# Preparing the next image in pieces inside the attention supertiles

### What is the reference?

```python
# tokens: shifted copies of x (left, right, top, bottom), a 1x1 conv, 2x2 patches, a linear layer
x_cat = jnp.concatenate([x, x_l, x_r, x_t, x_b], axis=1)
out = jnp.einsum('bchw,oc->bohw', x_cat, conv_w) + conv_b[None, :, None, None]
h = patches_2x2(out) @ lin_w.T + lin_b                  # 4 x 3136 x 128
h = jnp.concatenate([h, txt], axis=1)                   # 4 x 3264 x 128
# attention over all 3264 tokens of an image, 8 heads of 16
y = layernorm(h)
Q, K, V = (einsum('bsd,hde->bhse', y, W) + b for W, b in ((Wq, bq), (Wk, bk), (Wv, bv)))
h = h + concat_heads(softmax(Q @ K.T / 4) @ V) @ Wo + bo
# product keys: 8 heads, top 8 of 128 in each half, top 8 of the 64 sums: 64 rows of a table per token
y = layernorm(h)
s, idx = top_k(einsum('nhcf,hcef->nhce', y @ Wq_ffn.T + bq_ffn, keys), 8)
best_s, best_pos = top_k(s[:, :, 0, :, None] + s[:, :, 1, None, :], 8)
v = gelu(einsum('nd,nhkd->nhk', y, w_down[indices])) * softmax(best_s)
h = h + einsum('nhk,nhkd->nd', v, w_up[indices])
```

### What does the change do?

Only the first image still has a `build`. The tokens, keys and values of the images after it are prepared in pieces of four rows of patches (224 tokens) within the supertiles of the image before: two pieces in two of its supertiles, one in each other from the third or first on; the text is one more unit. The jobs of a piece (convolution, rows, columns, keys, values) take their turns in the same three PSUM banks as the row chunks, all are evicted by VectorE, and VectorE also normalizes the piece. The results go to DRAM. In the last supertile of an image the keys and values of the next one are loaded head by head, as soon as the old image's head is done; those of the last heads are loaded in the first supertile after it. The columns that a supertile projects its queries from are loaded from DRAM too. The row chunks of the next image's first heads are issued in the last supertile of the image before, as within an image. Tiles of the first build move into the space of the gather ring.

```diff
+PR = 4
+PTOK = PR * NP
+PT = PTOK // 2
+NPIECE = NP // PR
+LATE_FROM = (NPIECE - 2) * PTOK
+START2 = {0: (("conv", "a"), ("cols", "t")), 1: (("rows", "a"), ("keys", "t")), 2: (("values", "t", 0), ("cols", "a")),
+          3: (("keys", "a"), ("conv", "b")), 4: (("values", "a", 0), ("values", "a", 1), ("rows", "b")),
+          5: (("cols", "b"),), 6: (("keys", "b"),), 7: (("values", "b", 0), ("values", "b", 1))}
+ONE = {0: (("conv", "a"),), 1: (("rows", "a"),), 3: (("cols", "a"),), 4: (("keys", "a"),),
+       7: (("values", "a", 0), ("values", "a", 1))}
+LAST = {0: (("conv", "a"),), 1: (("rows", "a"), ("conv", "b")), 2: (("cols", "a"), ("rows", "b")), 3: (("keys", "a"),),
+        4: (("values", "a", 0), ("values", "a", 1), ("cols", "b")), 5: (("keys", "b"),),
+        6: (("values", "b", 0), ("values", "b", 1))}
...
-            with eng.Fori(1, B) as b:
-                build(b)
-                supertile(b * SUP, 0, True, True, True, False, True)
...
+            supertile(SUP - 1, 0, SUP - 1, True, True, True, True, True, LAST, NPIECE - 2, NPIECE - 1, IMAGE_JOBS - 12)
+            with eng.Fori(1, B - 1) as b:
+                supertile(b * SUP, b, 0, True, True, True, True, True, FIRST, 0, b * IMAGE_UNITS, b * IMAGE_JOBS)
+                with eng.Fori(1, SUP - 1) as s:
+                    supertile(b * SUP + s, b, s, True, True, True, True, True, ONE, s, b * IMAGE_UNITS + s + 1,
+                              b * IMAGE_JOBS + 6 * s + 3)
...
 # SyncE
+                def load_keys(m, image, h, lo, hi):
+                    sp.wait_ge(x_ready, m * PER_X + (h + 1) * XCH)
+                    settled(sp)
+                    for r in range(NPART):
+                        sp.dma_start(kst[r * E:(r + 1) * E, h, lo:hi],
+                                     kp_dram[h * E:(h + 1) * E, KPART[r], bass.ds(image * NPAD + lo, hi - lo)]).then_inc(keys_in[h], 16)
+                def load_values(m, image, h, t0, t1):
+                    sp.wait_ge(pv_done, m * PER_W + (h + 1) * WCH)
+                    settled(sp)
+                    rows = v_dram[bass.ds(image * NPAD + t0 * P, (t1 - t0) * P), h * E:(h + 1) * E]
+                    sp.dma_start(vh[:, h, t0:t1, 0:E], rows.rearrange("(t p) e -> p t e", p=P)).then_inc(values_in[h], 16)
...
+                    if swap and h:
+                        load_keys(g, b + 1, h - 1, 0, LATE_FROM)
+                        if h == H - 2:
+                            sp.wait_ge(parts_stored, (n + 2) * 16)
+                            settled(sp)
+                            for i in range(H - 2):
+                                load_late(g, b + 1, i)
...
 # VectorE
+                def norm_unit(slot):
...
+                    for t in range(nt):
+                        last = dve.bn_stats(st[0:m, t, :], prow[0:m, t, :])
+                    unstep(last)
+                    settled(dve)
+                    for t in range(nt):
+                        last = dve.bn_aggr(mv[0:m, t, :], st[0:m, t, :])
+                    unstep(last)
+                    rsqrt(nt, unstep)
+                    for t in range(nt):
+                        last = dve.tensor_scalar(pxrow[0:m, t, :], prow[0:m, t, :], mv[0:m, t, 0:1], ln[0:m, 3, t:t + 1],
+                                                 ALU.subtract, ALU.mult)
+                    last.then_inc(unit_normed, 1)
+                def job(kind, slot, part=0):
+                    at, turn = order.job(kind, slot, part)
+                    m, w = (P, P) if slot == "t" else (PT, PTOK)
+                    dve.wait_ge(r_ready, at + 1)
+                    settled(dve)
+                    if kind == "conv":
+                        dve.tensor_scalar(pt[:, :], ROWS[turn][:, 0:PTOK], cols[:, 2:3], None, ALU.add).then_inc(r_free, 1)
+                    elif kind == "rows":
+                        dve.tensor_copy(prow[0:PT, :, :].rearrange("p t d -> p (t d)"), ROWS[turn][0:PT, 0:2 * D]).then_inc(r_free, 1)
+                    elif kind == "cols":
+                        dve.tensor_copy(pxt[:, 0:w], ROWS[turn][:, 0:w]).then_inc(r_free, 1)
+                    elif kind == "keys":
+                        dve.tensor_scalar(pkey[:, 0:w], ROWS[turn][:, 0:w], cols[:, 1:2], None, ALU.add).then_inc(r_free, 1)
+                        split(pkey[:, 0:w], pparts, w, usstep).then_inc(unit_split, 1)
+                    else:
+                        dve.tensor_copy(pval[0:m, part, :], ROWS[turn][0:m, 0:D]).then_inc(r_free, 1)
...
+                        if p == 3 and h in norms:
+                            norm_unit(norms[h])
+                        if p == 9:
+                            for todo in plan.get(h, ()):
+                                job(*todo)
...
 # TensorE
+                def conv(slot, k0, k1):
+                    at, turn = order.job("conv", slot)
...
+                    for k in range(k0, k1):
...
+                        last = pe.matmul(ps[:, i0:i1, j0:j1], w_tap[:, k, :],
+                                         pslab[:, r0:r0 + 2 * (i1 - i0 - 1) + 1:2, c0:c0 + 2 * (j1 - j0 - 1) + 1:2],
+                                         start=(k == 0), stop=(k == len(TAP_ORDER) - 1))
...
+                        if h in plan and p in (8, 9):
+                            taps = len(TAP_ORDER) // 2 if plan[h][0][0] == "conv" else 0
+                            if p == 8 and taps:
+                                conv(plan[h][0][1], 0, taps)
+                            for todo in plan[h] if p == 9 else ():
+                                if todo[0] == "conv":
+                                    conv(todo[1], taps if todo is plan[h][0] else 0, len(TAP_ORDER))
+                                else:
+                                    job(*todo)
```

More of the change, by code:

```diff
@@ L88, with slots, jobs_of @@
 MAX_AT = 8
+PR = 4
[3 more added lines that the diff above has]
+LATE_FROM = (NPIECE - 2) * PTOK
+NONE = {}
+START1 = {3: (("conv", "a"),), 4: (("rows", "a"),), 5: (("cols", "a"),), 6: (("keys", "a"),),
+          7: (("values", "a", 0), ("values", "a", 1))}
+START2 = {0: (("conv", "a"), ("cols", "t")), 1: (("rows", "a"), ("keys", "t")), 2: (("values", "t", 0), ("cols", "a")),
+          3: (("keys", "a"), ("conv", "b")), 4: (("values", "a", 0), ("values", "a", 1), ("rows", "b")),
+          5: (("cols", "b"),), 6: (("keys", "b"),), 7: (("values", "b", 0), ("values", "b", 1))}
+FIRST = {0: (("conv", "a"), ("cols", "t")), 1: (("rows", "a"), ("keys", "t")), 2: (("values", "t", 0),), 3: (("cols", "a"),),
+         4: (("keys", "a"),), 7: (("values", "a", 0), ("values", "a", 1))}
+ONE = {0: (("conv", "a"),), 1: (("rows", "a"),), 3: (("cols", "a"),), 4: (("keys", "a"),),
+       7: (("values", "a", 0), ("values", "a", 1))}
+LAST = {0: (("conv", "a"),), 1: (("rows", "a"), ("conv", "b")), 2: (("cols", "a"), ("rows", "b")), 3: (("keys", "a"),),
+        4: (("values", "a", 0), ("values", "a", 1), ("cols", "b")), 5: (("keys", "b"),),
+        6: (("values", "b", 0), ("values", "b", 1))}
+def slots(plan):
+    return [s for s in "tab" if any(job[1] == s for jobs in plan.values() for job in jobs)]
+def jobs_of(plan):
+    return sum(len(jobs) for jobs in plan.values())
+JOBS = {"text": 3, "piece": 6}
+IMAGE_JOBS = JOBS["text"] + NPIECE * JOBS["piece"]
+assert IMAGE_JOBS % 3 == 0 and jobs_of(START1) + jobs_of(START2) + 9 * jobs_of(ONE) + jobs_of(LAST) == IMAGE_JOBS
+assert jobs_of(FIRST) + 11 * jobs_of(ONE) + jobs_of(LAST) == IMAGE_JOBS
+IMAGE_UNITS = NPIECE + 1
 SUB_HEADS = ((1, 2), (5, 6))
@@ L124, in weighed, with before, __init__, chunk @@
     return g * PER_W + n // XCH * WCH + n % XCH // 2 + 1
[L127 to L154, removed]
+def before(plan, h):
+    return 2 * NCH * h + 2 * sum(h > at + 1 for heads in SUB_HEADS for at in heads) + \
+        sum(len(jobs) for at, jobs in plan.items() if h > at + 1)
+class Order:
+    def __init__(self, g, plan, jobs, att=True):
+        self.g, self.plan, self.att = g, plan, att
+        self.base = 0 if zero(g) else g * PER_R - 8 + jobs
+    def chunk(self, h, i):
+        if zero(self.g):
+            return 2 * NCH * h + i, (2 * NCH * h + i) % 3
+        at = before(self.plan, h) + i
+        return self.base + at, (at - 8) % 3
+    def sub(self, a, c4):
+        if not self.att:
+            return self.base + 4 * a + c4, (4 * a + c4 - 8) % 3
+        return self.chunk(SUB_HEADS[a][c4 // 2] + 1, 2 * NCH + c4 % 2)
+    def job(self, kind, slot, part=0):
+        for at, jobs in self.plan.items():
+            for i, job in enumerate(jobs):
+                if job[:2] == (kind, slot) and (len(job) < 3 or job[2] == part):
+                    return self.chunk(at + 1, 2 * NCH + 2 * sum(at in heads for heads in SUB_HEADS) + i)
+def row_chunks(h, p, ahead):
     chunks = []
     for later, at, start in ((1, R_LEAD, sum(R_EARLY)), (2, R_EARLY, 0)):
[L158 removed]
         if h + later < H or ahead:
[L160 removed]
+            chunks += [(h + later, start + sum(at[:p]) + i) for i in range(at[p])]
     return chunks
```

(158 more changed lines are left out.)

296 lines of the change are left out of this document (196 added, 100 removed).

### What did one profiled run look like?

The page is one execution under the profiler, slowest core; times in us unless marked ns, Lnnn a source line. Parts: engine busy times, 40 slices in busy tenths (PEclk is TensorE's granted clock), DMA queues, the critical chain, the costliest instruction groups (busy, mean ns, idle before and its releaser), DMA issues.

```text
span 9182.5 us, 198835 instructions
## 1 busy us (share of the span) xinstructions
PE 7854.7 (86%) x47380; PEld 3217.3 (35%) x47380; DVE 7532.2 (82%) x35753; ACT 5558.6 (61%) x13680; POOL 6370.4 (69%) x6660
## 2 busy tenths in 40 slices
PE   6988888888788888888798888888878888888873
PEld 3333333333333333333333333333333333333331
DVE  5888888886788888888598888888859888888873
ACT  1666666664566666666366666666636666666652
POOL 0377777776477777777467777777737777777777
PEclk8999999999899999999899999999989999999996
DMA  3133333334333333333523333333353333333332
GB/s 87 51 110 110 112 110 112 110 111 140 87 96 110 112 110 111 111 111 110 135 79 108 112 110 111 111 110 112 108 125 87 112 109 112 111 110 112 110 107 82
DMA packets 465921, 983.15 MB, mean 107 GB/s; under 512 B 140553, under 2 KB 248716, under 8 KB 464652
## 3 DMA queue, kind: packets, MB, share of 16 engines
q0 software_dynamic: 315392, 856.06, 32.5%
q1 hardware_dynamic: 149260, 112.60, 4.9%
HBM read 934.25 MB, written 33.88 MB: 105 GB/s over the span
## 4 chain that ended last, share of the span: by engine, by line
POOL 62%; issue 22%; PE 8%; DVE 4%; DMA 1%; SPq 0%; ACT 0%; POOLq 0%; DVEq 0%; ACTq 0%
POOL gathered L564 62%; PE bank L1158 2%; DVE mxp L919 1%; PE bank L1294 1%; PE bank L1227 1%; PE bank L1325 1%; PE bank L1245 1%; DMA gathered<-in_table,idx 1%; DMA key_stack<-k_parts 0%; DVE gathered L847 0%; PE bank L1206 0%; SPq L457 0%; PE bank L1200 0%; DVE xd L847 0%; DVE shared L984 0%
## 5 line engine op out<-in xcount | busy, mean ns | idle before, releaser
L564 POOL DMA_INDIRECT gathered<-in_table,idx x6656 | 6370.2, 957 | 2795.8 <-issue 2046.7
L692 ACT ACTIVATE probs<-bank 128x512 f32<-128x512 f32 x5408 | 3160.1, 592 | 1986.1 <-PE bank L1325 1859.1
L919 DVE TENSOR_REDUCE mxp<-bank 128x1 f32<-128x512 f32 (+1 forms) x5824 | 3461.3, 634 | 662.6 <-PE bank L1245 574.1
L1245 PE MATMUL bank<-key_stack,query_stack 96*128 96x512 bf16 (+1 forms) x5824 | 2107.5, 382 | 768.3 <-DVE mxp L919 695.3
L660 ACT ACTIVATE gathered<-gathered,gv 128x128 f32<-128x128 f32 x6656 | 2351.9, 392 | 185.0 <-DVE gv L893 165.6
L1325 PE MATMUL bank<-query_stack,key_stack 128*128 128x256 bf16 x10816 | 2143.0, 284 | 99.7 <-issue 91.5
L847 DVE CUSTOM_DVE_ANT_0 gathered<-x2c,gathered 128x128 f32<-128x128 f32 x6656 | 1798.2, 279 | 471.0 <-DMA gathered<-in_table,idx 468.9
L1227 PE MATMUL bank<-gathered,idf 128*128 128x512 f32 x3328 | 1961.6, 675 | 185.6 <-ACT gathered L660 169.9
L1294 PE MATMUL bank<-probs,values 128*32 128x256 f32 x21632 | 1969.1, 409 | 50.8 <-issue 50.1
L1325 PEld LDWEIGHTS bank<-query_stack,key_stack 128*128 128x128 bf16 x10816 | 872.6, 103 | 2124.1 <-issue 1761.9
L1245 PEld LDWEIGHTS bank<-key_stack,query_stack 96*128 96x128 bf16 x5824 | 587.8, 101 | 1158.8 <-DVE mxp L919 996.7
(11 more groups left out here) (129 smaller groups left out, 4301.5 us busy)
## 6 DMA issues: line engine op xcount, KB each, us to landing
gathered<-in_table,idx POOLq DMA_INDIRECT x6656
query_stack<-q_parts SPq DMA_DIRECT2D x1248, 16.0 KB
key_stack<-k_parts SPq DMA_DIRECT2D x144, 128.0 KB, 4.9
probs<-in_x SPq DMA_DIRECT2D x12, 1008.0 KB, 7.6
q_parts<-qparts SPq DMA_DIRECT2D x52, 192.0 KB
k_parts<-shared SPq DMA_DIRECT2D x24, 384.0 KB, 3.0
slab<-in_x SPq DMA_DIRECT2D x8, 1008.0 KB, 5.5
slab<-in_x SPq DMA_DIRECT2D x8, 952.0 KB, 6.2
```

Source lines behind the costliest of these rows:

```text
L564: pool.indirect_dma_start(gat[0:rows, (j % RING) * PAIR + k, :], None, table, bass.IndirectOffsetOnAxis(ap=idx[a][0:rows, col:col + 1], ax ...
L692: act.activation(probs[:, n % 4, :], SCORES[n % 2][:, :], ACT.Exp, scale=E ** -0.5)\
L919: dve.tensor_reduce(mxp[:, a, c:c + 1], ROWS[row_bank(n, h, i)][:, 0:CW[c]], AX_X, ALU.max).then_inc(r_free, 1)
L1245: pe.matmul(ROWS[row_bank(n, h, i)][:, 0:CW[c]], qst[0:SROWS, h, a * P:(a + 1) * P], kst[0:SROWS, h, c * CH:c * CH + CW[c]], start=True, s ...
```

### How long did it take before?

| | before |
|---|---|
| time, median of 3 | 9189.58 us |
| profiled execution | 9184.36 us, span 9182.5 us |
| busy: TensorE, VectorE, ScalarE, GpSimd | 86%, 82%, 61%, 69% |
| chain that ended last | GpSimd 62%, issue 22%, TensorE 8%, VectorE 4% |
| gathers on GpSimd | 6656, mean 957 ns |
| 1920 to 2080 us (supertiles): busy TensorE, VectorE, ScalarE, GpSimd | 140.82, 140.56, 105.91, 121.32 us |
| 2200 to 2340 us (a build): the same | 110.37, 60.96, 25.02, 45.73 us |

### Did it help?

New time over old: 0.9833, so faster.

| | before | after |
|---|---|---|
| time, median (runs side by side) | 9188.31 us | 9034.56 us (9029.68 to 9035.66) |
| ratio | | 0.9833, 95% interval 0.9816 to 0.985 |
| profiled span | 9182.5 us | 9027.4 us |

The kernel became faster by about 154 us, not by the 340 us that were forecast; 9034.56 lies above the range.

The account below looks back on a forecast made before the run. GpSimd's gathers were taken to bound the kernel: 373.6 us first wait + 8417 + about 16 us tail gave some 8807 us of span. Adding 35 us for late supertiles and 7 us from span to median, it forecast 8850 us, 8795 to 8970.

Parts of the forecast that it names:

- the range: Whole kernel's time after the change: forecast 8850 us, between 8795 and 8970, with a chance of 0.95 for faster.
- That GpSimd set the pace before, and the builds lay on its path: Whole kernel before: GpSimd's gathers, about 161 us per supertile, set the pace; three builds, some 372 us, delay it.
- The floor: Whole kernel without three builds: 373.6 + 8417 + about 16 us, some 8807 us of span, if supertiles keep up.
- The busy time that a piece adds: TensorE and VectorE per supertile: a piece adds 5 + 2 us to TensorE and an estimated 7 us to VectorE.
- 156 to 159 us: just under GpSimd: Supertile with a piece: other engines' time, from about 149 us plus a piece's work, stays below GpSimd's 161 us.
- The ring of four groups evens out a late step: Gather ring between GpSimd and the other engines: its four groups absorb a late step; no separate size given.
- The rival named in the prediction: Shared three banks: jobs stall VectorE and TensorE, 37 supertiles take 172 us, about 9215 us total; chance of slower 0.03.
- The extra 35 us for double pieces and reloads: Last supertile of an image, two pieces and key/value loads: some 10 us over, three times, a few others little; 35 us.

### Why was the prediction wrong?

**The main cause.** A piece's layer norm is 18 VectorE steps, each waiting for the one before, placed all in a row at one place, in head 2 of the heads 0 to 7 that a supertile walks through. The row lasts 5.4 us, and for 6.2 us VectorE takes no row maxima; the three PSUM banks fill, the next matmul in TensorE's program needs one of them, and TensorE idles 5.7 us and then goes on for 6.2 us at a granted clock of 0.52, the level of 1.2 GHz. A supertile with one piece so took 166.5 us where GpSimd's gathers need 161.7, in 27 of them 130 us. With the same instructions spread two to a step the kernel took 8884 us instead of 9035, a ratio to the kernel before of 0.9654 instead of 0.9833; the 27 supertiles then cost 35 us instead of 130.

**That GpSimd set the pace before, and the builds lay on its path: right.** Without them its waits for TensorE fell from 375.5 to 29.0 us. The size was a little too small: by the starts of the gathers the three builds cost 130, 133 and 136 us, 400 us, where 372 were taken from the longest waits alone. The floor was right as well: 8807 us of span were forecast if GpSimd alone set the pace, and with the statistics of the layer norm left out the span was 8819.8 us.

**The busy time that a piece adds: right.** About 7 us for each engine were estimated; one supertile after the change shows TensorE 147.99 and VectorE 146.31 us busy, and one before it 141.67 and 139.54. A part of TensorE's 6 us is the lower clock: with the layer norm spread it was busy 144.79 us, at a mean granted clock of 0.97 instead of 0.94.

**"156 to 159 us: just under GpSimd": this step failed.** It took 149 us, read right after a build, as what the other engines need for a supertile, added 7 us of busy time (the upper end, 159, has no working), and set the sum against GpSimd's 161, as if VectorE's 7 us and TensorE's 7 us ran beside each other and in any order. Measured were 166.5 us. Here two engines hand three banks to each other, and while VectorE did a row of its own work TensorE stood. Head 2 went from 18.3 to 26.2 us, for some 4 us of instructions; 5.4 of the 7.9 us are idle time of TensorE and 2.5 the same matmuls at the lower clock. Head 0, with the convolution, takes 22.7 us, and 17.7 on average in the last image, which prepares no next one. The base was perhaps low too, but no run shows it: the 149 us were read in a stretch without a jump back of the loop over supertiles, and head 7 of a supertile with one piece takes 23.6 to 25.9 us where such a jump follows and 21.7 to 22.8 where none does.

**"The ring of four groups evens out a late step": not of one in every supertile.** The ring holds gathered rows, so that GpSimd can run ahead for a while. Supertiles that are all longer than GpSimd's 161.7 us set the pace all the same. GpSimd shows it: beside the first wait it waits 184 us for row numbers, in 36 places, and 48 us with the layer norm spread.

**The rival named in the prediction was of the right kind.** It said that the jobs in the shared banks stall the two engines against each other, but priced it at 172 us per supertile and 9215 us in all, and gave "slower" a chance of 0.03; 166.5 us came of it, which takes back part of the gain and not all. What stalled was also not one of the jobs that use the banks, but VectorE's work beside them.

**The extra 35 us for double pieces and reloads: too small.** The first three supertiles and the changes of image gave back 32 + 36 + 42 + 13 = 123 us. About half of that is the same row again: with the layer norm spread, 59 us were left. In two of the changes VectorE waits 15.2 and 16.9 us for the text; in the first of them SyncE issues it 16 us after the supertile's first exponential, behind the reloads. Putting the text's work one head later brought nothing (9041 us), as the slab of the first piece is as late; issuing both first, with the layer norm spread, cut the wait from 14.6 to 5.3 us, and its worth in time lies within the uncertainty of the runs.

**What is left.** With the layer norm spread, single pieces still take 163.0 us, and leaving the statistics out altogether brings 162.1 us and 8839 us. So the amount of work costs about 45 us beside the 150 to 164 us (by the medians, by the ratios) of the row. The convolution's 12 taps in two blocks were not varied, and the idle time of TensorE was not varied apart from the lower clock behind it; a matmul of one form took 0.61 us after the gap and 0.38 before it.

The Trainium skill's page "TensorE: Matmul & The Clock Gate", section "What's actually happening", says that the engine's clock is gated to 1.2 GHz when it has been idle and is 2.4 GHz when it is kept busy; the trace agrees, with a granted clock of 1.00 in the 6.4 us before the gap, 0.52 in the 6.2 us after it, and 1.00 over the whole head with the layer norm spread. The Trainium skill's page "VectorE: DVE Perf Modes", section "Rules for kernel authors", advises for chained operations to lower their number and not their semaphores. Leaving 17 of the 18 steps out did save 45 us beyond the spread, but here the larger part, 150 to 164 us, came from the same number in other places.

### What carries over to other kernels?

Before work is moved into the gaps of two engines that share a small ring of buffers, ask how long the new work keeps one of them from the ring without a break, and whether the other's next instruction needs a free buffer meanwhile, not only how much busy time it adds: here 18 short dependent steps in a row of 5.4 us made a head 8 us longer, and two per step cost little, while a stretch of 8.6 us without a row maximum did no harm where TensorE had the convolution to do. Read the spare time per iteration from a whole loop iteration that nothing else paces, and treat a margin of a few per cent as none. A wait taken away at the consumer comes back at the next one if the transfers are late for a common reason, so look at the issuing queue first.

### What was not expected of the hardware?

- Independent dots of 128x128 between the dependent 128x2 instructions lengthen the row by little: 11 of them (0.28 us each in the trace) take it from 4.7 to 5.4 us only.
- SyncE needs about 0.47 us per DMA issue (12 in 5.69 us), so that reloading the keys head by head, six issues for each part of a head, fills much of the queue at a change of image: 22 issues of keys in a row took 10.18 us there, and two more rows of 12 took 5.50 and 5.69.
- The jump back of the loop over supertiles seems to cost 2 to 3 us each time (head 7 in the changed kernel: 23.6 to 25.9 us with it, 21.7 to 22.8 without). No run was made for it, so the cause is not shown.
